# A conv-scan, attention and mixture-of-experts block with no filling matmuls behind its scan

**Profile.** One profiled execution on the slowest core, in us unless ns is written; L12 is line 12 of the kernel. 1 busy time (PEld: TensorE's weight loads), 2 busy tenths in 40 slices (PEclk: granted clock), 3 DMA queues, 4 the chain that ended last, 5 costly groups with the idle time before them and its releaser, 6 DMA issues.

```text
span 151.8 us, 3614 instructions; the slowest of 8 cores (150.5 to 151.8 us)
## 1 busy us (share of the span) xinstructions
PE 136.0 (90%) x1527; PEld 116.3 (77%) x1527; DVE 92.8 (61%) x202; ACT 59.1 (39%) x136; POOL 55.1 (36%) x61
## 2 busy tenths in 40 slices
PE   7787999798888877989999999799999899999993
PEld 7666689766666655678887888698777798999992
DVE  3565699999999999944616575864655504040211
ACT  3029757665444445501042435005248040353240
POOL 0350906666777777731240000037400101119300
DMA  6799999998940000000000000000000000000000
GB/s 123 190 263 238 233 278 232 210 253 261 417 174 0 0 0 4 0 0 4 0 0 4 0 4 2 4 0 0 4 0 4 0 0 4 0 0 6 0 0 26
DMA packets 2122, 11.16 MB, mean 74 GB/s; under 512 B 365, under 2 KB 846, under 8 KB 1882
## 3 DMA queue, kind: packets, MB, share of 16 engines
q1 hardware_dynamic: 2106, 10.93, 27.7%
HBM read 10.84 MB, written 0.10 MB: 72 GB/s over the span
## 4 chain that ended last, share of the span: by engine, by line
PE 47%; DVE 8%; issue 2%; POOL 1%; ACT 0%; DVEq 0%
PE banks L447 17%; PE banks L857 6%; PE banks L442 6%; PE banks L678 6%; PE banks L716 2%; PE banks L708 2%; DVE states L1038 2%; PE banks L622 1%; PE banks L699 1%; POOL norm_rstd L1411 1%; PE banks L641 1%; DVE sp_three L1134 1%; DVE y_s L1131 1%; DVE y_s L1129 1%; PE banks L594 1%
## 5 line engine op out<-in xcount | busy, mean ns | idle before, releaser
L1454 POOL TENSOR_TENSOR states<-states,C_rows 128x1024 f32<-128x1024 f32 x11 | 26.2, 2384 | 11.7 <-DVE states L1038 10.2
L442 PE MATMUL banks<-warm 128*128 128x128 bf16 x420 | 28.4, 226 | 1.3 <-DVE warm L905 1.0
L442 PEld LDWEIGHTS banks<-warm 128*128 128x128 bf16 x420 | 26.2, 102 | 3.4 <-issue 1.0
L1038 DVE TENSOR_TENSOR_SCAN states<-sp_three,banks 128x512 f32<-128x512 f32 x24 | 27.9, 1204 | 0.3 <-ACT sp_three L1314 0.3
L525 PEld LDWEIGHTS banks<-parts,slot_store 128*128 128x128 f32 x192 | 23.8, 190 | 5.3 <-issue 5.2
L525 PE MATMUL banks<-parts,slot_store 128*128 128x256 f32 x192 | 26.4, 289 | 1.0 <-ACT sp_three L1314 0.8
L1314 ACT ACTIVATE sp_three<-banks,a_neg 128x255 f32<-128x255 f32 x48 | 18.8, 473 | 17.0 <-PE banks L525 17.0
L1411 POOL TENSOR_TENSOR norm_rstd<-norm_var,half 128x2 f32<-128x2 f32 (+1 forms) x5 | 3.6, 720 | 37.3 <-DVE norm_var L901 37.3
L1102 DVE TENSOR_REDUCE slot_store<-banks 128x2 fp32r<-128x512 f32 (+1 forms) x18 | 9.9, 597 | 10.7 <-PE banks L678 10.7
L1031 DVE TENSOR_TENSOR banks<-banks,B_rows 128x512 f32<-128x512 f32 x24 | 15.3, 684 | 0.0
L447 PE MATMUL banks<-fT,w_up 96*128 96x128 f32 x120 | 14.5, 277 | 0.0
(11 more groups left out here) (194 smaller groups left out, 189.4 us busy)
## 6 DMA issues: line engine op xcount, KB each, us to landing
w_up<-w_up_dram SPq DMA_DIRECT2D x1, 2880.0 KB, 30.0
w_dn<-w_dn_dram SPq DMA_DIRECT2D x1, 2880.0 KB, 36.1
w_qkv<-w_qkv_dram SPq DMA_DIRECT2D x2, 720.0 KB, 15.7
rows_of<-rows_of_dram SPq DMA_DIRECT2D x1, 770.0 KB, 11.0
w_o<-w_o_dram SPq DMA_DIRECT2D x2, 288.0 KB, 16.3
consts<-consts_dram SPq DMA_DIRECT2D x1, 474.0 KB, 7.6
second<-second_dram SPq DMA_DIRECT2D x1, 459.0 KB, 5.1
b_ex<-b_ex_dram SPq DMA_DIRECT2D x1, 384.0 KB, 36.7
```

What stands on the lines that cost most here:

```text
L442: nc.tensor.matmul(where, warm[:, :], warm[:, :], start=True, stop=True, skip_group_check=True)
L1038: nc.vector.tensor_tensor_scan(state[g % HELD][:, order], decays[g % 2][:, order], now[:, order], 0.0, ALU.mult, ALU.add).then_inc(scan_do ...
L1454: nc.gpsimd.tensor_tensor(now[:, :], now[:, :], C_rows[:, :], ALU.mult).then_inc(cmul_done, 1)
```

**Old kernel.**

| what | value |
|---|---|
| time, median of 3 runs (lowest to highest) | 154.48 us (153.86 to 154.63) |
| the profiled execution's own time | 153.57 us |
| its span on the slowest core; on all cores | 151.8 us; 150.5 to 151.8 us |
| granted TensorE clock of the eight cores | 0.999 to 1.0 |
| TensorE busy | 136.0 us, 90% of the span |
| VectorE, ScalarE, GpSimd busy | 92.8, 59.1, 55.1 us |
| all filling matmuls | 420, 28.4 us busy in matmul records |

**Reference program.**

```python
x = x + conv_scan(group_norm(x))                 # (4, 16, 16, 192): selective scan in 4 directions
t = tokens(x)                                    # (4, 256, 192)
t = t + attention_causal(layer_norm(t))          # 12 heads of 16
u = layer_norm(t)
h = layer_norm(u) * ln1_g + ln1_b
u = u + attention_full(h) @ out_w.T + out_b      # second attention, not causal
u = u + gelu(u @ mlp_w1 + mlp_b1) @ mlp_w2 + mlp_b2
xm = layer_norm(u) * ln2_g + ln2_b
comb = top2_softmax(xm @ gate_w.T + gate_b)      # 4 experts
for e in range(4):
    u = u + comb[..., e:e+1] * (gelu(xm @ exp_w1[e] + exp_b1[e]) @ exp_w2[e] + exp_b2[e])
t = t + u
```

**Patch.** All eleven calls of `keep_busy` from the beginning of the first attention on are taken out: 12 + 12 + 8 + 54 fills in the first attention, 6 + 16 + 8 in the second, 8 + 4 + 42 + 8 in the MLP and in front of the experts. The calls in front of the first attention stay, and so does every other instruction, in its order.

```diff
                     if causal:
-                        keep_busy(12, banks[:, 5, JOB:JOB + TILE])
                         pe.wait_ge(hT_done[0], 2)
                         project(0)
...
                         pe.wait_ge(loads["w_o0"], 16)
-                        keep_busy(12, banks[:, 4, 0:TILE])
                         pe.wait_ge(ctx_done[0], 2)
                         for g in range(QUADS - 1):
                             for tl in range(TILES):
                                 project_context(g, tl)
-                        keep_busy(8, banks[:, 4, 0:TILE])
                         for tl in range(TILES):
                             pe.wait_ge(ctx_done[0], QUADS + tl)
                             project_context(QUADS - 1, tl).then_inc(proj_done[0], 1)
-                        keep_busy(54, banks[:, 4, 0:TILE])
                     else:
...
                         context(1, 0)
-                        keep_busy(6, banks[:, 1, 0:TILE])
                         pe.wait_ge(p_done[1], 5)
                         context(2, 0)
                         pe.wait_ge(loads["w_o1"], 16)
-                        keep_busy(16, banks[:, 1, 0:TILE])
                         pe.wait_ge(ctx_done[1], 1)
...
                         project_context(2, 0).then_inc(proj_done[1], 1)
-                        keep_busy(8, banks[:, 1, 0:TILE])
...
                 ffn_turn(0)
-                keep_busy(8)
                 up(0)
-                keep_busy(4)
                 down(0)
-                keep_busy(42)
                 ffn_turn(1)
-                keep_busy(8)
                 up(1)
```

**Predicted.** The prediction took a chain of waits through TensorE, broken by input pauses, as the bound. Fill removal saves 1.1 us (153.3 us); two clock-loss pauses cost 3 to 5, less 1.1: 156.4 to 158.4, forecast 157.0 us, range 152.9 to 160.5.

**Outcome.** Slower: a run takes 6.6% more time than it did.

Without the eleven calls the kernel takes 165.38 us (median of 4 runs, 163.22 to 170.34) against 154.3 us (153.86 to 154.63): 6.6% longer, ratio 1.0657 with a 95% interval of 1.0598 to 1.0716. The ratio stands on the two runs that count as undisturbed (163.22 and 164.84 us), and the profiled one, 165.91 us, is not among them. The loss of clock told here is in all four: each has a core with a mean granted clock of 0.926 or less. In the run of 164.84 us one core has a span of 163.0 us at 0.906, and the other seven 154.5 to 158.0 us at 0.946 to 0.967.

A forecast was written before the change was run, and what follows sets the result against it.

The forecast's parts named there:

- the time would rise because the grant falls: Whole kernel: without fills the granted clock may drop to half rate; slower by over 0.5% had chance 0.60.
- the long pauses behind the first attention and the first down projection: TensorE would stand still about 3 us behind the first attention and 2.6 us behind the first down projection.
- 1.5 to 2.5 us lost per pause: Work behind each long pause takes twice as long at the lower clock; two pauses cost 3 to 5 us.
- The two terms: Clock losses behind the first attention and behind the first down projection, 1.5 to 2.5 us each, 3 to 5 together.
- The two other stretches: Two further places where TensorE would stand still for some 2 us; no loss was counted for them.
- the one pause counted there: TensorE's pause of 2.6 us behind the first down projection, estimated to lose 1.5 to 2.5 us.
- The 1.1 us to be saved: Removing fills that outlast the input they wait beside saves 1.1 us, giving 153.3 us if the clock stays full.
- The six fills ahead of the second attention's last context: The 6 fills at 116.36 delay the last context; removal was worth 0.20 of their 0.44 us.
- the eight ahead of the first attention's last projection: The 8 fills at 97.99, 0.45 us long, hold back the projection VectorE needs next; removal was worth 0.35 us.
- The four in front of the first down projection: The 4 fills at 124.30 were to give back all their 0.23 us.
- the other short calls: The remaining short fills were together to give back about 0.35 us.
- The strongest way to the other side: Pauses under 3.1 us leave the grant at 1.00 on every core: 153.3 us; faster by over 0.5% had 0.27.

**Why the forecast of 157.0 us was too low.**

The main cause of the measured 165.4 us is TensorE's granted clock. With the fills it stood at 0.999 to 1.0 on all eight cores; without them it fell to the lower of its two levels (1.2 for 2.4 GHz) on every core, with means of 0.896 to 0.967. On the slowest core of the trace the second attention took 24.49 us in place of 16.95, at a grant of 0.50 from 104 to nearly 124 us, and the first expert layers 11.60 in place of 6.71. With the fills of the first attention put back alone the kernel took 159.2 us; with all but those put back it took 155.3 us in one run and 160.5 to 162.6 in three. Both parts of the change cost time, and in the traces of both the grant fell where the time was lost.

- That the time would rise because the grant falls, and that the long pauses behind the first attention and the first down projection would come to 2.6 to 3 us, was right: they are 2.71 and 2.60 us, and the grant fell on all cores.
- The step that failed is the size of the loss, "1.5 to 2.5 us lost per pause", 3 to 5 us for two. Only part of the work behind a pause was taken as slow. In the trace nearly all of it can be: the 6.01 us of matmuls in front of the first expert's down projection took 10.95 us on the slowest core, 4.9 us more, and behind the first attention TensorE worked at half its rate for some 20 us there, 7.5 us more. The two terms were 12.4 us.
- The two other stretches, in which TensorE was to stand still for some 2 us, were put at nothing without a reason. Behind the one ahead of the MLP, whose longest pause came to 0.85 us, the grant fell on four of eight cores, and the MLP took 1.6 to 3.0 us longer there. Behind the other, a pause of 1.86 us in the first attention, it fell on two, one of them the slowest.
- That the slowest of eight cores counts was said, but the term was sized for a typical one. In the second attention seven cores lost 0.8 to 1.0 us, below the forecast, and one lost 7.5 us; from the MLP on, those seven lost 3.2 to 6.3 us, above the 1.5 to 2.5 of the one pause counted there. With only the first attention's fills out, two of eight cores fell far behind (158.2 to 160.8 us against at most 154.7) in each of three runs, and none in the fourth, which took 155.3 us. Those runs have no trace, and the long stay is read from the spans. With eight cores it was the likely case here, not the tail; which core it strikes, and that 155.3 us came out once, is chance as far as these runs show.
- The 1.1 us to be saved were 0.7. With the seven short calls taken out and the long ones kept, the stretch behind the scan was 0.68 us shorter, and runs at a full grant took 153.1 us against 153.8. The six fills ahead of the second attention's last context were worth about 0.37 us, not 0.20, and the eight ahead of the first attention's last projection gave about 0.3 where 0.35 was reckoned. The four in front of the first down projection gave nothing, since it then waited for ScalarE inside (2.23 us in place of 2.02), and the other short calls nothing that shows, where 0.23 and 0.35 us were reckoned.
- The range ended at 160.5 us and so held the losses of most cores, not those of the slowest. The strongest way to the other side, that pauses under 3.1 us leave the grant at 1.00, did not come about on any core. It can on single ones: with only the first attention's fills out, one core of eight stayed at 1.00 through pauses of 1.86 and 2.62 us.

The Trainium skill, "TensorE: Matmul & The Clock Gate", Part 1, tells that the gate has two states, half and full rate, and is set by how busy TensorE has been of late. The trace agrees on the levels: steady stretches show 0.50 or 1.00. On busyness the measurement is narrower: fills of the same number and length on 32 rows and columns left no pause over 0.16 us in front of the experts, and the grant still fell there on six of eight cores (160.0 us in place of 153.8). The same part says of the window in which the gate judges activity that it runs freely, that "it doesn't reset when your kernel starts", and that the point of change varies for that reason. That fits eight cores with one program of which one lost 7.5 us and seven about 1 us in the same stretch; no run here shows the window itself.

**What to carry to other kernels.**

A filling matmul that outlasts its input costs some tenths of a microsecond (0.7 us for seven calls here), and a fall of the clock costs several microseconds; price the fall by all the solid TensorE work behind the pause at twice its time, and by the unluckiest core. Look at the granted clock of every core and of several runs before fills are taken out: with the seven short calls out, 154.2 us as a median hid runs of 153.1 us at a full grant and others of up to 155.0 us. A filler that only keeps the records full isn't a substitute for one that uses the whole array.

**What the runs showed of the hardware that was not expected.**

- The grant can stay at 0.50 while TensorE is busy 4.00 us of every 4: from 104 to nearly 124 us on one core, in the second attention. The seven other cores, with the same instructions, were back at 1.00 by about 108 us. Why that one didn't rise is left open.
- Pauses below 2 us were enough on some cores: behind a pause of 1.86 us the slowest core's grant was 0.57 in the stretch of 96 to 100 us, while TensorE was already busy for 3.40 us of it. Six cores kept 1.00 behind the same pause. Ahead of the MLP no pause was longer than 0.85 us, but several stood close together (2.24 us busy in 4), and the grant fell on four cores.
- The same pause doesn't decide alone: with only the first attention's fills out, a pause of 2.6 to 2.7 us was followed by a fall on most cores and by none on one.
- Fills that use 32 rows and columns take the same 2.51 us for 42, but hold the grant on fewer cores: it fell on six of eight in front of the experts.
